# Batch 0's layer norm moved into the stage in front, feed-forward weights in halves, one softmax scaling on ScalarE

**Trace summary.** How to read it: one execution, slowest core, us unless ns; L and a number is a source line. 1 busy time by engine, 2 the same in 40 slices (tenths; PEclk the granted TensorE clock), 3 DMA queues, 4 the chain that set the end, 5 groups by cost and what they waited for, 6 DMA issues and landing times. The chain is left out here.

```text
span 2361.8 us, 38130 instructions
## 1 busy us (share of the span) xinstructions
PE 2125.6 (90%) x13024; PEld 1883.2 (80%) x13024; DVE 1721.5 (73%) x3573; ACT 1275.7 (54%) x2873; POOL 728.9 (31%) x715
## 2 busy tenths in 40 slices
PE   7999879999999979999889679989998999996896
PEld 6888778888898967888668568778877887885686
DVE  6555558788887876555488578878887887886785
ACT  5333267667676765333344346666665666664442
POOL 3100032222232313000045354434443443442344
PEclk9999889999998998999899789999999999998898
DMA  4000220000000001000200211111211121112001
GB/s 184 1 1 0 58 77 12 1 11 0 11 0 0 1 30 71 1 0 1 89 1 0 72 34 38 46 41 44 51 37 38 46 51 40 46 46 72 1 1 36
DMA packets 35270, 76.02 MB, mean 32 GB/s; under 512 B 10402, under 2 KB 14500, under 8 KB 31908
## 3 DMA queue, kind: packets, MB, share of 16 engines
q1 hardware_dynamic: 35140, 74.33, 10.8%
HBM read 34.99 MB, written 2.10 MB: 16 GB/s over the span
## 5 line engine op out<-in xcount | busy, mean ns | idle before, releaser
L1925 POOL TENSOR_TENSOR mha_swapped<-mha_swapped,mha_sin 128x512 f32<-128x512 f32 x128 | 167.3, 1315 | 315.9 <-DMA mha_swapped<-mha_raw 315.3
L463 ACT ACTIVATE moe_silu<-bank 128x512 f32<-128x512 f32 x112 | 67.1, 599 | 319.1 <-PE bank L63 319.0
L545 DVE TENSOR_TENSOR moe_h<-moe_silu,bank 128x512 f32<-128x512 f32 x112 | 77.0, 687 | 201.8 <-ACT moe_silu L463 194.0
L1929 POOL TENSOR_TENSOR mha_raw<-mha_raw,mha_swapped 128x512 f32<-128x512 f32 x128 | 174.7, 1366 | 142.1 <-DVE mha_raw L1956 142.1
L988 ACT ACTIVATE mha_core_p<-bank,mha_core_neg_max 128x512 f32<-128x512 f32 (+3 forms) x256 | 133.4, 525 | 118.3 <-DVE mha_core_neg_max L979 118.3
L61 PE MATMUL bank<-moe_xT_hi,moe_w_hi 128*128 128x512 f32 x448 | 180.1, 402 | 2.8 <-DVE moe_xT_lo L245 2.8
L62 PE MATMUL bank<-moe_xT_lo,moe_w_hi 128*128 128x512 f32 x448 | 179.1, 400 | 0.0
L63 PE MATMUL bank<-moe_xT_hi,moe_lo 128*128 128x512 f32 x448 | 177.7, 397 | 0.0
L1452 POOL TENSOR_TENSOR mla_q_sin<-mla_q,mla_sin 128x128 f32<-128x128 f32 x128 | 56.2, 460 | 357.3 <-ACT mla_q L1362 357.2
L988 ACT ACTIVATE mla_core_p<-bank,mla_core_neg_max 128x512 f32<-128x512 f32 (+3 forms) x256 | 134.4, 528 | 51.5 <-DVE mla_core_neg_max L979 51.5
L999 DVE TENSOR_SCALAR mha_core_p<-mha_core_p,mha_core_inv 128x512 f32<-128x512 f32 (+3 forms) x256 | 157.0, 634 | 6.8
(11 more groups left out here) (301 smaller groups left out, 7585.3 us busy)
## 6 DMA issues: line engine op xcount, KB each, us to landing
mha_swapped<-mha_raw SPq DMA_DIRECT2D x256, 128.0 KB, 2.3
mha_nat_nat<-in_L_attn_pairs SPq DMA_DIRECT2D x8, 1024.0 KB, 8.3
moe_nat<-in_L_ffn_tiles SPq DMA_DIRECT2D x4, 1536.0 KB, 12.8
moe_nat<-in_L_ffn_tiles SPq DMA_DIRECT2D x4, 1152.0 KB, 9.7
mla_batch<-mla_down SPq DMA_DIRECT2D x4, 640.0 KB, 3.2
x<-in_L_attn_hidden_states SPq DMA_DIRECT2D x4, 512.0 KB, 7.6
mla_nat_o<-in_L_attn_o SPq DMA_DIRECT2D x1, 2048.0 KB, 11.4
ffn_nat_g<-in_L_ffn_w_gate SPq DMA_DIRECT2D x2, 1024.0 KB, 7.9
```

Of the source, the lines that this page charges most:

```text
L545: dve.tensor_tensor(h[n % 2][:], silu[n % 2][:], u_bank[n % 2][:], ALU.mult).then_inc(s_h, 1)
L1925: pool.tensor_tensor(swapped[:, i, :], swapped[:, i, :], sin[:], ALU.mult).then_inc(s_sin, 1)
L1929: pool.tensor_tensor(raw[:, i, :], raw[:, i, :], swapped[:, i, :], ALU.add).then_inc(s_rot, 1)
```

**Timings so far.**

| | before |
|---|---|
| median of three runs | 2362.38 us |
| the profiled execution: its own time / its span | 2363.52 us / 2361.8 us |
| TensorE matmul busy | 2125.6 us (90%) |
| VectorE busy | 1721.5 us (73%) |
| ScalarE busy | 1275.7 us (54%) |
| GpSimd busy | 728.9 us (31%) |
| mean granted TensorE clock | 0.952 |
| softmax scaling in `mha` (line 999, VectorE), 256 instructions | 157.0 us, 634 ns each |

**Computes.**

```python
x = x + 0.5 * _L0_ffn_ref(_layernorm(x, axis=-1), ...)   # shared experts and 8 routed ones, top 2
x = x + _L0_attn_ref(_layernorm(x, axis=-1), ...)        # latent attention, 16 heads
x = x + 0.5 * _L0_ffn_ref(_layernorm(x, axis=-1), ...)
x = x + 0.5 * _L1_ffn_ref(_layernorm(x, axis=-1), ...)   # gate and up 256 x 1024, 2:4 sparsity, down
x = x + _L1_attn_ref(_layernorm(x, axis=-1), ...)        # normalises once more; 16 heads of 128, rotary, causal
x = x + 0.5 * _L1_ffn_ref(_layernorm(x, axis=-1), ...)
```

**Change tried.** A norm object for every stage is made at program level, with its buffers and the normalised rows `xn` shared by all stages. Each stage gets its own norm and the next stage's (`after`), and for batch 0 runs the next stage's statistics, power and scaling near its own end; `ahead` is true for all stages but the first, which then skip that work at their start. The feed-forward's gate and up weights are loaded and waited for in column halves (`g`, `u`, then `h`, `v`). In `mha`, the scaling of the softmax's longest rows (part 0, 512 columns) goes from VectorE to ScalarE for all 64 heads (16 heads in each of four batches). `mha` also clears its output banks later, waits for its columns by a semaphore of their own, and splits batch 0's x before it prepares the output bias.

```diff
+    def dve_first(self, dve, x_final, at_least):
+
+        dve.wait_ge(x_final, at_least)
+        self.dve_stats(dve, 0, lambda t: self.c.x[:, t, :])
+
+    def act_first(self, act, turned):
+
+        act.wait_ge(turned, B * KD)
+        self.act_normal(act, 0, lambda t: self.c.xn[:, t, :], lambda t: self.c.x[:, t, :])
...
+                        if n == ST + 3 and last_batch and after:
+                            after.act_first(act, x.turned)
...
+                if ln.ahead:
+                    split_up(0)
+                    x.act(act, 0)
+                    for n in range(1, ST):
...
+                        if last_batch and after and n == 2:
+                            after.dve_first(dve, s_x, 2)
...
+            for q, part in enumerate((m, {"g": "h", "u": "v"}[m])):
+                cols = slice(q * FI // GB, (q + 1) * FI // GB)
+                self.loads[part] = [(self.up[m][:, :, cols], w[source][:, :, cols])]
...
+                for part in "guhvd":
+                    weights.load(sp, part)
...
+                        weights.wait(act, m if q == 0 else {"g": "h", "u": "v"}[m])
...
+                if ln.ahead:
+                    split_up(0, range(2))
+                    x.act(act, 0)
+                    split_up(0, range(2, UP_PARTS))
...
+                if after:
+                    after.act_first(act, x.turned)
                 split_hi(B - 1, 1)
...
+                with pool.Fori(1, B - 1) as b:
                     low(b, 0)
                     add(b - 1)
                     low(b, 1)
+                if after:
+                    after.pool(pool, 0)
+                    if isinstance(after, Twice):
+                        after.pool_again(pool, 0)
+                low(B - 1, 0)
+                add(B - 2)
...
+                if ln.ahead:
+                    low_up(0, range(2))
+                    x.dve(dve, 0)
+                    low_up(0, range(2, UP_PARTS))
+                    ln.dve_stats(dve, 1, lambda t: c.x[:, t, :])
...
+                with dve.Fori(2, B - 1) as b:
                     around(b)
+                if after:
+                    after.dve_first(dve, s_added, 2)
+                around(B - 1)
+                if isinstance(after, Twice):
+                    after.dve_again(dve, 0)
...
+    def act_norm_first(self, act, n):
+
+        act.wait_ge(self.inverted, n * 3 + 1)
+        (i,) = self.PARTS[0]
+        act.activation(self.row(i), self.row(i), ACT.Copy, scale=self.inv[:, i:i + 1]).then_inc(self.normed_act, 1)
...
+        if part == 0 and self.first_by_act:
+            return
...
+        if self.first_by_act:
+            if part == 0:
+                pe.wait_ge(self.normed_act, n + 1)
+            if part < 2:
+                pe.wait_ge(self.normed, n * 2 + 1 + part)
...
+                    if tail == H - 2 and last and after:
+                        after.act_first(act, x.turned)
...
+                    if tail == H - 3 and last and after:
+                        after.dve_first(dve, s_y, 2)
...
+                pe.wait_ge(s_row, 4)
+                core.pe_clear(pe, bo[:])
...
+                if not ln.ahead:
+                    normal(0, lambda t: c.x[:, t, :])
+                act.wait_ge(s_columns, 16)
                 x.act(act, 0)
...
+                core.act_norm_first(act, 0)
...
                         core.act_exp(act, n + 1, 1)
+                        core.act_norm_first(act, n + 1)
                         core.act_exp(act, n + 1, 2)
...
+                    if tail == H - 2 and last and after:
+                        after.act_first(act, x.turned)
...
                     split(i, 0, i)
+                x.dve(dve, 0)
+                keep(0)
...
+                    if tail == H - 3 and last and after:
+                        after.dve_first(dve, s_y, 2)
...
+        norms = [(Twice if block is mha else Norm)(nc, name + "_ln", c, i > 0) for i, (block, name, _, _, _) in enumerate(todo)]
+        norms.append(None)
...
```

More of the change, by code:

```diff
@@ L157, with __init__ @@
     STEPS = TB + 3
-    def __init__(self, nc, ctx, name, c):
-        self.c = c
-        sb = lambda n, s, d=F32: ctx.enter_context(nc.sbuf_tensor(f"{name}_{n}", s, d))
+    def __init__(self, nc, name, c, ahead):
+        self.c, self.ahead = c, ahead
         self.steps = nc.alloc_semaphore(f"{name}_steps")
         self.var, self.inv, self.shifted, self.done = (nc.alloc_semaphore(f"{name}_{n}") for n in ("var", "rstd", "shifted", "xn"))
-        self.stats, self.both = sb("stats", [P, NT, 6]), sb("both", [P, NT, 2])
-        self.apart, self.mean, self.var_eps, self.rstd, self.shift = (
-            sb(n, [P, NT]) for n in ("apart", "mean", "var_eps", "rstd", "shift"))
+        self.stats, self.both = c.ln_stats, c.ln_both
+        self.apart, self.mean, self.var_eps, self.rstd, self.shift, self.again, self.plus = c.ln_columns
+    def dve_first(self, dve, x_final, at_least):
[4 more added lines that the diff above has]
+        self.act_normal(act, 0, lambda t: self.c.xn[:, t, :], lambda t: self.c.x[:, t, :])
     def dve_stats(self, dve, b, rows):
@@ L299, in moe_weights, with moe @@
     return place
-def moe(nc, c, name, w, weights, following, starts=False):
+def moe(nc, c, name, w, weights, following, ln, after, starts=False):
     with ExitStack() as outer:
@@ L480, in batch @@
                     split_hi(MT - 1)
[L482 to L485, removed]
+                if ln.ahead:
+                    split_up(0)
+                    x.act(act, 0)
+                    for n in range(1, ST):
+                        split_up(n)
+                else:
+                    for n in range(ST):
+                        split_up(n)
+                    normal(0, lambda t: c.x[:, t, :])
+                    x.act(act, 0)
                 for n in range(ST):
@@ L502, in _ @@
                 pool.memset(expert_of[:], 0.0).then_inc(s_made, 1)
-                ln.pool(pool, 0)
+                if not ln.ahead:
+                    ln.pool(pool, 0)
                 pool.wait_ge(s_made, 2)
@@ L613, in _ @@
                 dve.memset(gate[:], 0.0).then_inc(s_zero, 1)
[L614 to L617, removed]
+                if ln.ahead:
+                    split_up(0)
+                    x.dve(dve, 0)
+                    for n in range(1, ST):
+                        split_up(n)
+                else:
+                    stats(0)
+                    for n in range(ST):
+                        split_up(n)
+                    x.dve(dve, 0)
                 dve.wait_ge(s_zero, 1)
@@ L635, in place, with ffn @@
         for m, source in zip("gu", ("w_gate", "w_up")):
-            self.loads[m] = [(self.up[m][:], w[source])]
+            for q, part in enumerate((m, {"g": "h", "u": "v"}[m])):
+                cols = slice(q * FI // GB, (q + 1) * FI // GB)
+                self.loads[part] = [(self.up[m][:, :, cols], w[source][:, :, cols])]
         self.loads["d"] = [(self.down[:], w["w_down"])]
     return place
-def ffn(nc, c, name, w, weights, following):
+def ffn(nc, c, name, w, weights, following, ln, after):
     with ExitStack() as outer:
@@ L679, in _ @@
             def _(sp):
-                for m in "gud":
-                    weights.load(sp, m)
+                for part in "guhvd":
+                    weights.load(sp, part)
                 following.load_ahead(sp)
@@ L790, in around @@
                     magnitude(b, 0, 3)
-                split_up(0, range(UP_PARTS))
-                normal(0, lambda t: c.x[:, t, :])
-                x.act(act, 0)
+                if ln.ahead:
+                    split_up(0, range(2))
+                    x.act(act, 0)
+                    split_up(0, range(2, UP_PARTS))
+                else:
+                    split_up(0, range(UP_PARTS))
+                    normal(0, lambda t: c.x[:, t, :])
+                    x.act(act, 0)
                 split_up(1, range(UP_PARTS))
@@ L823, in add @@
                         pool.tensor_tensor(rows2(b, i), half_out[:, 2 * i:2 * i + 2, :].rearrange("p t d -> p (t d)"),
-                                           rows2(b, i), ALU.add)
-                for b in range(B):
+                                           rows2(b, i), ALU.add).then_inc(s_added, 1)
+                for b in range(1 if ln.ahead else 0, B):
                     ln.pool(pool, b)
@@ L834, in _ @@
                 low(0, 1)
-                with pool.Fori(1, B) as b:
+                with pool.Fori(1, B - 1) as b:
                     low(b, 0)
@@ L838, in _ @@
                     low(b, 1)
+                if after:
+                    after.pool(pool, 0)
+                    if isinstance(after, Twice):
+                        after.pool_again(pool, 0)
+                low(B - 1, 0)
+                add(B - 2)
+                low(B - 1, 1)
                 add(B - 1)
@@ L895, in low_up @@
                         dve.tensor_tensor(lo, src, hi.bitcast(F32), ALU.subtract).then_inc(s_up_lo, 1)
```

(66 more changed lines are left out.)

23 lines of the change are left out of this document (6 added, 17 removed).

**Estimate beforehand.** The prediction took TensorE to bound the kernel, idle at the stage boundaries. From 2362.4 us it took 31.9 for the starts, added 5 for moved work and took 4 for the scaling: 2331.5, said as 2331, range 2315 to 2347.

**After the run.** Faster: a run takes 1.8% less time than it did.

| | before | after |
|---|---|---|
| median | 2362.44 us of 4 (2359.17 to 2363.94) | 2319.08 us of 4 (2316.99 to 2323.22) |
| ratio, 95% interval | | 0.9824 [0.9809, 0.984] |
| the profiled execution: its own time / its span | 2363.52 / 2361.8 us | 2323.22 / 2321.5 us |
| mean granted TensorE clock | 0.952 | 0.959 |

The account below looks back on a forecast made before the run.

Parts of the forecast that it names:

- The scaling: Second attention's heads: moving it to ScalarE frees about 0.63 us of VectorE a head, 4 us gained over 64 heads.
- The five starts: Stage boundaries: TensorE no longer waits for each new stage's first normalised batch, together 31.9 us won.
- the halves of the weights: Last feed-forward's start: up weights split late; with halves and no normalisation there, 7.9 us won.
- The tails: Ends of the stages in front: moved statistics on VectorE and normalising activations on ScalarE cost 5 us in all.
- The way to slower: 64 heads: ScalarE waits for the reciprocal, delaying the key split 0.6 us each, 38 us, giving 2369 us; slower 0.04.

**Why the kernel gained more than forecast.**

The kernel went from 2362.44 to 2319.08 us, ratio 0.9824 [0.9809, 0.984]. The forecast was 2331 us, in a range of 2315 to 2347 that holds the result, with 31 us won where 43.4 were. The main cause has two parts that add up. The rest of the change without the moved scaling, in the main the normalising of each stage's first batch inside the stage in front, is worth 25 us: with the scaling put back on VectorE and all the rest kept, the kernel took 2338.93 us beside 2363.79 for the kernel before on that chip. Moving the 512-column scaling of the second attention off VectorE is worth 19 to 20 us: made alone in the kernel before, it took that from 2363.79 to 2344.64 us, and undone in the kernel after, it took that from 2319.08 to 2338.93 us.

**The scaling is the step that failed.** The forecast took 0.63 us of VectorE a head, the mean of the scaling in the page's table, and counted 4 us over 64 heads because TensorE was busy 562.66 of 600 us there and most of the rest would wait for something else. The mechanism was there; its size was off by a factor of four to five. Two readings went wrong. First, 634 ns was the mean of four shapes. By shape the trace has 281, 354 and 421 ns for the short rows, and 1498 ns for the 512 columns that were moved; the same shape takes 487 ns in the first attention. Second, a busy share of 94% shows how much idle time there is and not who causes it. Of that idle time TensorE spent 12.0 us waiting for the low part of the attention output, which VectorE computes behind the scaling; that fell to 4.3 us. All in all the heads became 15.6 us shorter, 12 us of it (780 less 725.75 against 764 less 722.01) idle time of TensorE. All of it lies behind the first batch: heads 1 to 16 took 210.1 us before and 211.2 after, heads 17 to 64 569.4 and 552.0.

**Why 1498 ns.** In the kernel before, 61 of the 64 scalings met one of GpSimd's two rotary instructions, 54 of them the add. Each of the 61 ended 0.28 to 0.29 us behind the instruction that it met, whether it had started 0.04 us ahead of it or 1.0 us after it; they took 1.31 to 1.63 us. The two that met no work of GpSimd took 0.49. With the scaling on VectorE still but ahead of the product that releases the add, it never met the add, took 592 ns in the mean, and the kernel 2323.69 us: 15.2 of the 19.9 us came back without another engine. There too the 33 that met neither rotary instruction took 0.49 us, and the 16 that were stretched ended 0.28 to 0.29 us behind GpSimd's product by the sine. That the time came back rests on the median: the trace of that kernel is of the longest of its five executions, 2335.49 us, in which heads 17 to 64 were 11.4 us shorter than with the scaling in its old place, but the first 16 were 8.4 us longer, for a reason that is not known. On ScalarE the scaling takes 729 ns beside the same adds. The Trainium skill, in "SBUF — State Buffer", section "Who interferes with whom", says that VectorE and GpSimd share one pair of SBUF ports as an exclusive lock, which a `tensor_scalar` can ask for, and that ScalarE waits for nobody. The runs agree in kind, with 1.31 to 1.63 us beside GpSimd's rotary work against 0.49 away from it. Had a scaling been shut out until an add's end at 1803.14 and then taken its whole 0.49 us, it would have ended at 1803.63; the trace has 1803.42. So it ends with GpSimd's instruction plus 0.28 us each time, and when it does the rest of its work is not shown.

**The five starts: 31.9 us forecast, 32.0 measured, by errors that cancelled.** The forecast took 31.9 us off the five stage starts that follow another stage; that the sum came out is luck. From block start to first matmul on the normalised rows the first attention won 7.5 us (5.3 forecast), the second mixture 7.4 (5.7), the first feed-forward 5.3 (5.3), the second attention 8.5 (7.7) and the last feed-forward 3.4 (7.9). The last one missed because the forecast let the halves of the weights bring it forward, from 14.1 us to 6.2, and they brought little or nothing. The first half of the up matrix is split 8.6 us after the first load is issued, the whole matrix 7.4 us after; the loads go in 1233 packets where there were 434, at 209 to 355 GB/s while the halves travel, against 388 to 461 for whole matrices. Over four traces with halves the first matmul came 8.8 to 10.7 us after the first issue, against 9.5 with whole loads. With whole loads in the kernel after, the time was 2316.65 us, no worse. So this start is now set by the landing and splitting of its weights, and taking the normalisation out of it wins only what had stood behind that. The Trainium skill, in "DMA: Bandwidth & Descriptors", section "Rules for kernel authors", asks for at least 1 MiB in a DMA for full bandwidth; the two sizes here, 1024 and 512 KB, agree by these rates, though the number of packets changed with the size.

**The tails: 5 us charged, up to 1.3 us seen in a stage.** The forecast charged 5 us for the moved normalisation at the ends of the stages in front. The first mixture became 3.1 us longer, but 2.4 of these were lost by 43 us of the span, long before its tail: the mean granted TensorE clock from 30 to 50 us was 0.83, against 0.91 in the kernel before. It was 1.00 there both in the kernel with the scaling on VectorE one place earlier, where the next stage began at 281.4 us, and in the kernel before with the scaling moved and nothing else, where it began at 280.1 and no work had been moved into this tail. So 0.6 to 1.3 us are left for the tail. The second mixture, 268.1 us before, took 268.6 after, and the first feed-forward 166.3 in place of 167.9. The 2.9 us that the first attention won in the trace are not to be put down to the change: with the scaling of the second attention moved and nothing else, the same stretch took 585.0 us, against 588.9 before and 585.9 after. The second attention's own tail isn't parted from its heads here.

**What the forecast had not seen: 6.7 us given back in the second attention's prelude**, from its first matmul on the normalised rows to the first transposed probabilities. The stage now reaches its first rotary swap, a small copy from SBUF to SBUF, while three weight loads of 1 MB are still under way. The swaps landed 6.1 us after issue, 2.3 before, and TensorE waited 10.3 us for the values' low part where it had waited 3.6. With these three loads issued behind the first swaps, the product that needs the swap came 3.7 us after its input's start in place of 9.35, TensorE's wait fell to 4.7 us and the prelude by 5.5 us (time 2314.92 us).

**The way to slower did not come.** The forecast's strongest way to a slower kernel had ScalarE waiting for the softmax's reciprocal and delaying the key's split by 0.6 us in each head. ScalarE waited 1.4 us for reciprocals in all 63 heads of the window and TensorE never for a key's high part, and VectorE's waits for it came to 55.1 us where they had been 53.6; ScalarE is busy 521 of 764 us there, and the work fits in what it idled.

**What to carry to other kernels.**

Price a moved instruction by its own shape and its own stage, and set it beside the same instruction elsewhere in the trace: a threefold duration was a neighbour's doing here, and one place earlier in the queue brought back most of what another engine did. When a start comes sooner, look at which transfers were done by then and are now still under way, and put small copies that the start needs ahead of large loads. Cutting a load helps only if the first piece lands sooner; read that from issue to landing before counting on it.

**What the runs showed of the hardware.**

- A 128x512 float32 scaling on VectorE takes 487 ns where it meets no GpSimd instruction on such a tile. In the kernel before it met GpSimd's rotary add or product 61 times; each time it ended 0.28 to 0.29 us behind that instruction, even when it had started 0.04 us ahead, and took 1.31 to 1.63 us. On ScalarE it takes 729 ns beside the same adds. GpSimd's add became longer where the scaling no longer met it, 1366 ns before and 1510 after; what lengthens it was not isolated.
- 128 KB copies from SBUF to SBUF landed in 2.3 us on quiet DMA engines and in 6.1 us (median) behind 3 MB of loads issued ahead of them.
- A 1 MB up matrix loaded as two column halves had its first half split 6.3 to 8.6 us after the stage's first load was issued (four traces), loaded whole 7.4 to 7.5 us after (three traces).
